# Triangle layers: ScalarE multiplies the output gates of group 7 with 1/rstd in row passes, in Pool's place

## What was changed

In the three triangle layers Pool's loop ends one group earlier, at `LAST` = 7. ACT, after its last strip copy of the layer, waits for the factor and multiplies the 16 rows of group 7 one by one, each a pass over 128 x 32 gates with the row's column of `rstd` as its scale. DVE's `scale_out(7)` waits for a semaphore of its own, which the last pass raises.

```diff
--- before.py
+++ after.py
@@ -271,7 +271,7 @@
             S[n] |= {k: sem(f"{k}{n}") for k in (
                 "normed", "normed_scalar", "centred", "squared", "guess_ready", "rstd_ready", "scaled", "scaled_pool",
                 "z_turned", "z_kept", "z_kept_vector", "projected", "gated", "operands",
-                "product", "tri_kept", "gate_scaled", "tri_turned", "tri_strips", "mixed_out", "const_mixed",
+                "product", "tri_kept", "gate_scaled", "gate_scaled_scalar", "tri_turned", "tri_strips", "mixed_out", "const_mixed",
                 "out_scaled")}
         b_flipped, b_kept, b_kept_vector = sem("b_flipped"), sem("b_kept"), sem("b_kept_vector")
         masked = sem("masked")
@@ -409,7 +409,7 @@
 
 
                 pool.wait_ge(rstd_out, TRIANGLES.index(n) + 1)
-                with pool.Fori(GATE_VECTOR[n], GROUPS) as g:
+                with pool.Fori(GATE_VECTOR[n], LAST) as g:
                     gate = gates[:, bass.ds(g * RPG * GATES, RPG * GATES)]
                     gate = gate.rearrange("p (t n r) -> p t r n", r=SET_ROWS, n=GATES)[:, :, :, 2 * CH:GATES]
                     r = rstd[:, bass.ds(g * RPG, RPG)].rearrange("p (t r) -> p t r", r=SET_ROWS)
@@ -567,6 +567,12 @@
                 act.wait_ge(spread_flipped, TRIANGLES.index(n) + 1)
                 act.activation(spread_turned[:, :], bank(LAST, SIDE), ACT.Copy).then_inc(spread_kept, 1)
                 keep_tri_strips(SPREAD_AT + 1, GROUPS)
+                act.wait_ge(rstd_out, TRIANGLES.index(n) + 1)
+                for row in range(LAST * RPG, SIDE):
+                    t, r = divmod(row, SET_ROWS)
+                    gate = gate_set(t).rearrange("p (n r) -> p r n", r=SET_ROWS)[:, r, 2 * CH:GATES]
+                    last = act.activation(gate_rstd[:, row * CH:(row + 1) * CH], gate, ACT.Copy, scale=rstd[:, row:row + 1])
+                last.then_inc(s["gate_scaled_scalar"], 1)
 
             keep_strips(0)
             triangle(0)
@@ -824,7 +830,9 @@
 
 
                 def scale_out(g):
-                    if g >= GATE_VECTOR[n]:
+                    if g == LAST:
+                        dve.wait_ge(s["gate_scaled_scalar"], 1)
+                    elif g >= GATE_VECTOR[n]:
                         dve.wait_ge(s["gate_scaled"], g + 1 - GATE_VECTOR[n])
                     dve.wait_ge(s["const_mixed"], g + 1)
                     dve.tensor_tensor(out_group(g), bank(g), group(gate_rstd, g), ALU.mult).then_inc(s["out_scaled"], 1)
```

## The computation

```python
def _L0_conv_ref(z, ...):
    zn = _layernorm(z, ln_in_w, ln_in_b)
    a = sigmoid(zn @ Wga + bga) * (zn @ Wla + bla)
    b = sigmoid(zn @ Wgb + bgb) * (zn @ Wlb + blb)
    k = einsum('bimc,bmjc->bijc', a, b)
    return sigmoid(zn @ Wgo + bgo) * (_layernorm(k, ln_o_w, ln_o_b) @ Wlo + blo)

x = x + L0(_gn(x)); x = x + L1(_gn(x)); x = x + L2(_gn(x)); x = x + L3(_gn(x))
```

## The kernel as it stood

| | |
|---|---|
| time, median of 3 runs | 302.09 us (301.72 to 302.57) |
| profiled execution, its own time | 302.1 us |
| its span | 300.3 us |
| PE busy | 252.1 us, 84% |
| DVE busy | 218.9 us, 73% |
| ACT busy | 168.7 us, 56% |
| POOL busy | 141.9 us, 47% |
| POOL gates times 1/rstd, L417, x18 | 29.5 us, mean 1672 ns |
| mean granted PE clock | 0.977 |

### One profiled run, no edit

How to read it: one execution, slowest core, us unless ns; L and a number is a source line. 1 busy time by engine, 2 the same in 40 slices (tenths; PEclk the granted TensorE clock), 3 DMA queues, 4 the chain that set the end, 5 groups by cost and what they waited for, 6 DMA issues and landing times.

```text
span 300.3 us, 5313 instructions
## 1 busy us (share of the span) xinstructions
PE 252.1 (84%) x1737; PEld 190.1 (63%) x1737; DVE 218.9 (73%) x564; ACT 168.7 (56%) x323; POOL 141.9 (47%) x167
## 2 busy tenths in 40 slices
PE   2888799999889887999989779988869779999850
PEld 1776355698768762555977769734459535588730
DVE  0787865469998879567799964359978795559992
ACT  2667577686333674883932451454548748776310
POOL 1300068425497000894739930499910028035495
PEclk9999799999999999999999999999979999999995
DMA  7600000000000000000000000000000000000015
GB/s 230 238 2 2 0 0 2 0 2 0 3 1 0 2 0 0 2 1 2 1 0 2 0 2 0 0 3 0 0 0 2 0 1 2 0 3 0 3 70 210
DMA packets 2760, 5.92 MB, mean 20 GB/s; under 512 B 304, under 2 KB 432, under 8 KB 2736
## 3 DMA queue, kind: packets, MB, share of 16 engines
q1 hardware_dynamic: 2448, 4.93, 4.5%
q10 hardware_dynamic: 288, 0.68, 0.7%
HBM read 3.51 MB, written 2.10 MB: 19 GB/s over the span
## 4 chain that ended last, share of the span: by engine, by line
PE 39%; DVE 23%; POOL 17%; issue 10%; ACT 5%; DMA 2%; POOLq 2%; ACTq 1%; SPq 0%; DVEq 0%
PE ps L997 15%; PE ps L978 7%; POOL ab L417 6%; POOL x L422 4%; PE ps L990 3%; DVE part_sums L783 3%; PE ps L1140 3%; POOL strip_raw L457 2%; DMA x<-x_grid 2%; DVE ab L739 2%; DVE ab L735 2%; DVE sums L698 2%; PE ps L950 2%; PE ps L935 2%; PE ps L1034 2%
## 5 line engine op out<-in xcount | busy, mean ns | idle before, releaser
L997 PE MATMUL ps<-w_folded,square 64*128 64x320 f32 x384 | 66.6, 463 | 9.7 <-DVE ab L739 3.9
L510 ACT ACTIVATE gates<-ps 128x384 f32<-128x384 f32 x96 | 47.0, 491 | 23.7 <-PE ps L997 21.5
L997 PEld LDWEIGHTS ps<-w_folded,square 64*128 64x128 f32 x384 | 33.1, 188 | 35.7 <-DVE ab L739 14.0
L739 DVE TENSOR_TENSOR ab<-ps,gates 128x256 f32<-128x256 f32 x88 | 37.0, 423 | 25.5 <-ACT gates L510 21.7
L417 POOL TENSOR_TENSOR ab<-gates,rstd x18 | 29.5, 1672 | 19.2 <-DVEq L812 19.2
L365 POOL TENSOR_TENSOR newton<-var,rstd 128x48 f32<-128x48 f32 x3 | 0.9, 285 | 79.3 <-DVE rstd L613 79.3
L1058 PE MATMUL ps<-w_out_folded,strip_raw 128*128 128x128 f32 x192 | 25.7, 278 | 1.1 <-ACT strip_raw L564 1.1
L492 ACT ACTIVATE strip_raw<-ps x24 | 13.8, 596 | 22.0 <-PE ps L935 14.5
L564 ACT ACTIVATE strip_raw<-ps x24 | 14.0, 597 | 20.0 <-PE ps L1052 20.0
L935 PE MATMUL ps<-params,x 128*128 128x128 f32 x96 | 17.5, 307 | 8.7 <-DMA params<-params_dram 4.8
L1058 PEld LDWEIGHTS ps<-w_out_folded,strip_raw 128*128 128x128 f32 x192 | 23.3, 192 | 2.0 <-ACT strip_raw L564 1.8
(11 more groups left out here) (167 smaller groups left out, 551.7 us busy)
## 6 DMA issues: line engine op xcount, KB each, us to landing
x<-x_grid SPq DMA_DIRECT2D x8, 256.0 KB, 6.2
x_new_grid<-x SPq DMA_DIRECT2D x8, 256.0 KB, 2.0
params<-params_dram SPq DMA_DIRECT2D x1, 713.0 KB, 7.4
params<-params_dram ACTq DMA_DIRECT2D x1, 598.5 KB, 5.8
params<-params_dram ACTq DMA_DIRECT2D x1, 64.0 KB, 4.0
```

The lines of the kernel that those rows point to most:

```text
L510: act.activation(dst, src[:, 0:GATES, :, :], ACT.Sigmoid).then_inc(s["gated"], 1)
L739: dve.tensor_tensor(dst, lin[:, GATES:PROJ, :, :], gate, ALU.mult).then_inc(s["operands"], 1)
L997: last = pe.matmul(ps[:, set_bank(t) + b, 0:FOLDED], strip(z_strips, t)[rows, :], w_folded[rows, :], start=True, stop=True)
```

## A guess before measuring

Pool's adds at the triangle layers' ends were taken to hold up the last stores and, in part, the next layers. Gains of 1.6 + 0.6 + 0.3 = 2.5 us took 302.1 to 299.6 us, range 298.7 to 301.0.

## On the chip

Change in run time: -0.79%.

The kernel with the change took 300.12 us (median of 6 runs, 299.39 to 300.33), the kernel before 302.57 us beside it (6 runs): a ratio of 0.9921, 95% interval 0.9906 to 0.9936, so 1.9 to 2.8 us less. The profiled execution took 300.11 us, its span is 298.3 us, 2.0 us less than before.

What follows compares the result with a forecast made beforehand.

Steps and rivals of the forecast that it cites:

- the first term: End of the last layer: all four of Pool's adds start one of six multiplies earlier, 9.68/6 = 1.6 us gained whole.
- the other two: Transitions to the next layer: an earlier Pool releases waiting engines, 0.6 us after layer 1 and 0.3 us after layer 0.
- The last layer, forecast 1.6 us: End of the last layer: the last stores wait for Pool's adds, which start 1.6 us earlier with one multiply fewer.
- After layer 1 forecast 0.6 us: After layer 1: PE's waits for Pool and VectorE's for ScalarE are released; VectorE's statistics have little slack, so 0.6 us.
- after layer 0 0.3 us: After layer 0: the same release by an earlier Pool, but the edge copies are missing, so 0.3 us.
- ScalarE's passes off the path: Triangle layer ends: 16 passes, at most 5.0 us, in the last layer end by 291.8, before group 7's scaling at about 292.4.
- this way to the other side: Layer ends: passes of 0.6 us each delay group 7's scaling and next layers' copies 4 us; about 306 us; slower 0.04.

## Looking back

### Why the prediction was right, and which of its terms were off

**The main cause.** The time fell because Pool, rid of one gate multiply, starts its adds to x earlier, and these adds are what the stores at the end of the kernel and the transposes of the next layer wait for. It is shown by putting one multiply of Pool back, with a result that nobody reads, while ScalarE kept its passes: it took 1.27 us, and the kernel took 302.46 us against 302.76 us before (ratio 0.9990, 0.9976 to 1.0004), so the gain was gone. The interval alone would leave room for 0.7 us; in the trace each of the three layer ends is 0.03 to 0.08 us longer than before. The change itself took 300.12 us against 302.57 us (ratio 0.9921, 0.9906 to 0.9936), so 2.45 us less. Forecast were 299.6 us, 2.5 us less than 302.1 us. The three layer ends, measured in the traces from the moment 1/rstd is ready, give 1.32 + 0.46 + 0.43 = 2.2 us; the forecast had 1.6 + 0.3 + 0.6 us for them. That the totals agree so closely is in part luck: the first term was 0.3 us too high, and the errors of the other two cancel.

**The last layer, forecast 1.6 us, measured 1.3 us.** The forecast held that Pool's adds are what the last stores wait for, and that they would start earlier by one gate multiply. The term was mis-sized: the multiply was taken as a sixth of the loop's 9.68 us, a mean. The loop with five multiplies takes 8.50 us in the trace after, so the one removed was worth 1.18 us. The view of that line in the kernel before gave it away: the last multiply starts at 290.0 and Pool's adds at 291.22. The start of the adds moved by 1.17 us against DVE's own gate multiplies, those of groups 0 and 1 that start when 1/rstd is there (from 9.95 to 8.78 us), the four adds took 5.83 us both times, and the remaining 0.15 us came at the stores. The path was read rightly: with the change made in the last layer alone, the end of the kernel was 1.4 us shorter (17.66 us from DVE's gate multiplies to the end of the span against 19.03 us), and the whole 300.96 us against 302.76 us (ratio 0.9951, 0.9936 to 0.9966).

**After layer 1 forecast 0.6 us, after layer 0 0.3 us; measured 0.4 to 0.5 us each.** The argument held that PE's wait of 1.65 us for Pool's first add would vanish and that only a small part of it would reach the end, because DVE's statistics for the next layer's norm follow with little slack. That held; the sizes were off. From the moment 1/rstd is ready to the aggregation of the next layer's statistics the kernel before needs 17.09 and 17.07 us, the changed one 16.63 and 16.64 us. The statistics start at the same point in both (90.47 - 78.71 = 11.76 us and 90.65 - 78.89 = 11.76 us after 1/rstd of layer 0), and the gain is that they then run without a gap: the wait of 0.35 us for ScalarE's strip copies, which waited for PE, which waited for Pool. The edge copies that Pool makes for layer 2 after layer 1, which PE waits for before the second channel mean, did cost something, but only 0.07 us: from the aggregation of the statistics to the use of the second channel mean it is 2.18 us before (174.65 to 176.83) and 2.11 us after (173.94 to 176.05). So the two transitions pay almost alike, where the forecast gave the first half as much as the second.

**ScalarE's passes off the path: right.** The forecast let the 16 passes take 315 ns each, 5.0 us at most; measured are 3.98 us for 16. A single pass lasts longer than 315 ns, 332 to 366 ns in the trace, but a new one starts every 249 ns, and so the bound on all of them held. They end 1.8 us before the scaling of group 7 in the last layer. At the start of a next layer the forecast let them delay ScalarE's first strip copies by up to 2 us; after layer 0 these start 9.29 us after DVE's gate multiplies, and 8.52 us without the passes, and nothing waited for them. Without the passes, and so without the gates of group 7 being scaled, the kernel took 300.20 us, with the same three stretches within 0.04 us. The room is narrow, though: with the passes doubled to 8 us the kernel took 305.75 us against 302.66 us (ratio 1.0111, 1.0077 to 1.0144). The prediction had named this way to the other side, with passes of 0.6 us each and a time of about 306 us. Its mechanism was shown at the two transitions, 2.17 and 2.15 us more than with the change, because DVE's scaling of group 7 waited 2.06 us for the passes; in the last layer it cost nothing.

By the Trainium skill, VectorE: DVE Perf Modes, section The TRN2 errata — SBUF-src ops pay a fixed extra latency per instruction, a ScalarE instruction from SBUF to SBUF takes 224 cycles and one per element at 1.2 GHz, an estimate of 213 ns for 32 elements. The trace has 249 ns from pass to pass, so the measured figure is higher and decides. By the Trainium skill, then, most of such a pass is fixed cost. The trace points the same way: ScalarE's strip copies, out of PSUM and with 512 elements instead of 32, follow each other at 0.49 us (two take 1.09 us, one 0.60 us).

**A tenth of a microsecond lost before layer 3.** At the aggregation of layer 3's statistics the changed kernel led by 0.78 us (220.17 against 220.95), and at 1/rstd of layer 3 by 0.68 us. In between, the granted PE clock is 0.50 in the kernel before and 0.53 in the changed one from 222 to 224 us, 0.68 and 0.61 from 224 to 226, and 1.00 from 226 on in both. Ten filler matmuls lie in PE's queue ahead of the centring products. They took 4.09 us from 222.04 in the changed kernel, against 3.26 us from 223.54 before. So the centring products start only 0.67 us earlier (225.97 against 226.64), though DVE began their input 1.5 us earlier (224.06 against 225.56). But the way from the aggregation to 1/rstd of layer 3, 60.32 us before and 60.42 us with the change, is 60.45 us with Pool's multiply put back, where the fillers took 4.09 us too, and 60.34 us without the passes, where they took 3.06 us. So the tenth doesn't follow the lead, and looks like a difference between executions. What sets when the clock falls and returns was not tried.

### What to carry to other kernels

When one instruction is taken out of a loop, price it by its own duration and not by the loop's mean: look up the start of the last one and of what follows. Here the mean gave 1.6 us and the instruction was worth 1.2 us. A wait that vanishes on one engine is worth only the time by which the engine behind it was really held up; here 1.65 us of PE's wait were worth 0.45 us, because VectorE's chain of statistics began at the same point. Work moved to an idle engine is free up to the room before its next consumer, 1.8 us in this case. With 4.0 us more of it the part beyond the room, 2.2 us, came back in full at the two transitions to a next layer, and not at the end of the kernel.

### What the runs showed of the hardware

Two VectorE adds of the same shape, 128x512 in float32 with both inputs in SBUF, took 1.66 us beside Pool's adds and 0.71 us when Pool was nearly done; Pool's own four adds took 5.83 and 5.38 us in the same two cases. In the second case, with ScalarE's passes doubled, VectorE's add started late, because it had waited for them. Counted from VectorE's gate multiplies it ended 1.2 us later than in the first, and Pool's adds 0.45 us earlier; the kernel's end came 0.25 us earlier. The Trainium skill, GPSIMD Engine Reference, Key points, states that Pool shares its SBUF interfaces with VectorE and contends with instructions of two SBUF inputs; the trace agrees, with 0.95 us on one add.

After an idle stretch of PE of about 2.6 us, five of the six profiled executions show the granted clock at 0.5 (the 1.2 GHz level) for a part of the next microseconds, and one stays at 1.00 (2.4 GHz). The stretch around it took 105.5 us in that one and 106.6 to 106.8 us in the others. A shorter idle stretch came before a fall too: in the kernel with doubled passes PE was idle for 1.94 us before the first channel mean of layer 1, and the clock was 0.66 from 100 to 105 us, 0.53 in the first of these.
